# MoE routing inside an attention: shorter VectorE pieces on more tiles, and three batches of tiles for four

## The diff under test

The rates are split into `guess` (first estimate and one Newton step) and `refine` (two more), logits and choose are placed apart, and `place` is split into `own_ranks` and `place`. Each piece of batch 0 gets a step of its own. The batches are 14, 12 and 6 tiles in place of 14, 10, 4 and 4. The scatters of batch 0 go out five, five and four at a time in place of two.

```diff
--- before.py
+++ after.py
@@ -722,26 +722,33 @@
                     dve.wait_ge(stats, i * 3 - 1)
                     dve.nop(nofuse=True)
                     dve.tensor_copy(mv[:, bass.ds(i - 1, 1), :], ag[:].unsqueeze(1)).then_inc(stats, 1)
-                if route and i in RATED:
+                if route and i in GUESSED:
                     dve.wait_ge(stats, i * 3)
-                    route.rates(dve, RATED[i], mv)
+                    route.guess(dve, GUESSED[i], mv)
+                if route and i in REFINED:
+                    route.refine(dve, REFINED[i])
+                if route and i in WEIGHED:
+                    route.logits(dve, WEIGHED[i], mv)
                 if route and i in CHOSEN:
-                    route.logits(dve, CHOSEN[i], mv)
                     route.choose(dve, CHOSEN[i])
                 if route and i in COUNTED:
                     route.rank(dve, COUNTED[i])
+                if route and i in RANKED:
+                    route.own_ranks(dve, RANKED[i])
                 if route and i in PLACED:
                     route.place(dve, PLACED[i])
 
             steps(dve, step)
             if route:
                 dve.wait_ge(stats, TILES * 3)
-                route.rates(dve, LAST_BATCH, mv)
+                route.guess(dve, LAST_BATCH, mv)
+                route.refine(dve, LAST_BATCH)
                 route.logits(dve, LAST_BATCH, mv)
                 route.choose(dve, LAST_BATCH)
                 dve.wait_ge(route.counted, 1)
                 route.take_counts(dve, LAST_BATCH, ps_w)
                 route.rank(dve, LAST_BATCH)
+                route.own_ranks(dve, LAST_BATCH)
                 route.place(dve, LAST_BATCH)
 
 
@@ -1296,14 +1303,17 @@
 ROW = D + 4
 NOBODY = 4 * N
 MEAN, FACTOR, GATE, NUMBER = range(D, ROW)
-BATCHES = ((0, 14), (14, 24), (24, 28), (28, 32))
+BATCHES = ((0, 14), (14, 26), (26, 32))
 LAST_BATCH = len(BATCHES) - 1
 EARLY = 4
-RATED = {15: 0, 25: 1, 28: 2}
-CHOSEN = {16: 0, 26: 1, 29: 2}
-COUNTED = {18: 0, 27: 1, 30: 2}
-PLACED = {19: 0, 28: 1, 30: 2}
-SCATTERED = {**{22 + k: (2 * k, 2 * k + 1) for k in range(7)}, 30: range(14, 28), 31: range(28, 32)}
+GUESSED = {15: 0, 26: 1}
+REFINED = {16: 0, 27: 1}
+WEIGHED = {17: 0, 27: 1}
+CHOSEN = {18: 0, 28: 1}
+COUNTED = {20: 0, 29: 1}
+RANKED = {21: 0, 30: 1}
+PLACED = {22: 0, 30: 1}
+SCATTERED = {25: range(0, 5), 26: range(5, 10), 27: range(10, 14), 30: range(14, 26), 31: range(26, 32)}
 
 
 class Routed:
@@ -1386,7 +1396,7 @@
             last = pe.matmul(ps[:, DC * E8:(DC + 1) * E8], self.ones[:], wq[:, k, D:D + E8], start=(k == 0), stop=(k == DC - 1))
         return last
 
-    def rates(self, dve, b, mv):
+    def guess(self, dve, b, mv):
 
         at = slice(*BATCHES[b])
         scale, va, half, t = self.scale[:, at], self.va[:, at], self.half[:, at], self.t[:, at]
@@ -1394,10 +1404,19 @@
         dve.tensor_scalar(half, va, -0.5, None, ALU.mult)
         self.settle(dve, dve.tensor_scalar(t.bitcast(I32), va.bitcast(I32), 1, None, ALU.logical_shift_right))
         self.settle(dve, dve.tensor_scalar(scale.bitcast(I32), t.bitcast(I32), -1.0, float(0x5F3759DF), ALU.mult, ALU.add))
-        for k in range(3):
-            self.settle(dve, dve.tensor_tensor(t, scale, scale, ALU.mult))
-            self.settle(dve, dve.tensor_tensor(t, t, half, ALU.mult))
-            self.settle(dve, dve.scalar_tensor_tensor(scale, t, 1.5, scale, ALU.add, ALU.mult))
+        self.closer(dve, scale, half, t)
+
+    def closer(self, dve, scale, half, t):
+
+        self.settle(dve, dve.tensor_tensor(t, scale, scale, ALU.mult))
+        self.settle(dve, dve.tensor_tensor(t, t, half, ALU.mult))
+        self.settle(dve, dve.scalar_tensor_tensor(scale, t, 1.5, scale, ALU.add, ALU.mult))
+
+    def refine(self, dve, b):
+
+        at = slice(*BATCHES[b])
+        for k in range(2):
+            self.closer(dve, self.scale[:, at], self.half[:, at], self.t[:, at])
 
     def logits(self, dve, b, mv):
 
@@ -1470,15 +1489,19 @@
         self.settle(dve, dve.tensor_tensor(pos, inc, whole, ALU.subtract))
         self.settle(dve, dve.tensor_tensor(pos, pos, upto, ALU.add))
 
-    def place(self, dve, b):
+    def own_ranks(self, dve, b):
 
         at = slice(*BATCHES[b])
-        pos, rank, keep, slot = self.batch(b, self.pos), self.ranks[:, at], self.keep[:, at], self.slot[:, at]
+        pos, rank = self.batch(b, self.pos), self.ranks[:, at]
         self.settle(dve, dve.tensor_tensor(pos, pos, self.oh[:, at].rearrange("p t e -> p e t"), ALU.mult))
         dve.tensor_tensor(self.rows[:, at, FACTOR], self.scale[:, at], self.gate[:, at], ALU.mult)
         dve.tensor_copy(self.rows[:, at, GATE], self.gate[:, at])
         self.settle(dve, dve.tensor_reduce(rank, pos.rearrange("p e t -> p t e"), AX.X, ALU.add))
 
+    def place(self, dve, b):
+
+        at = slice(*BATCHES[b])
+        rank, keep, slot = self.ranks[:, at], self.keep[:, at], self.slot[:, at]
         self.settle(dve, dve.tensor_scalar(keep, rank, float(CAP), float(NOBODY), ALU.is_ge, ALU.mult))
         self.settle(dve, dve.tensor_tensor(rank, rank, keep, ALU.add))
         self.settle(dve, dve.tensor_scalar(slot, self.first[:, at], float(E8), float(CAP), ALU.add, ALU.mult))
```

## The program it belongs to

```python
x = x + attention0(layernorm(x), ctx, ctx)                # 16 heads of 16, 77 keys
x = x + product_key_experts(layernorm(x), ...)            # top-k of keys, 4096 small experts
x = x + attention1(layernorm(x), ctx, ctx, mask, ...)     # with rotary embedding and a mask
x = x + moe(layernorm(x), ...)                            # x is (4, 1024, 256) float32 throughout

def moe(inputs, Wr, br, W1, b1, W2, b2):                  # E = 8 experts, N = 4096 tokens, C = N // E
    probs = softmax(x @ Wr + br)
    gate, idx = max(probs), argmax(probs)
    mask = one_hot(idx, E)
    pos = (cumsum(mask, axis=0) * mask).astype(int32)     # a token's rank within its expert
    mask = mask * (pos < C)                               # what is over capacity is dropped
    expert_in = einsum('nd,nec->ecd', x, dispatch)        # each token times its gate, into slot pos
    h = relu(einsum('ecd,edf->ecf', expert_in, W1) + b1)
    eo = einsum('ecf,efd->ecd', h, W2) + b2
    return einsum('ecd,nec->nd', eo, combine)             # back to the token, times its gate
```

## The kernel as it stood

| | |
|---|---|
| median of 3 runs | 1807.21 us (1803.8 to 1809.09) |
| profiled execution | 1806.9 us, its span 1805.2 us |
| busy share of the span | TensorE 91%, VectorE 74%, ScalarE 37%, GpSimd 7% |
| first and last residual add of the second attention | 1426.97 and 1701.53 us |
| first operation of the routed experts (VectorE) | 1726.08 us |

### Profiler output for the unedited kernel

How to read it: one execution, slowest core, us unless ns; L and a number is a source line. 1 busy time by engine, 2 the same in 40 slices (tenths; PEclk the granted TensorE clock), 3 DMA queues, 4 the chain that set the end, 5 groups by cost and what they waited for, 6 DMA issues and landing times. The chain is left out here.

```text
span 1805.2 us, 47296 instructions
## 1 busy us (share of the span) xinstructions
PE 1649.3 (91%) x18008; PEld 1383.0 (77%) x18008; DVE 1327.5 (74%) x5035; ACT 675.1 (37%) x1814; POOL 133.4 (7%) x181
## 2 busy tenths in 40 slices
PE   2999995799999999999999999999977899898568
PEld 2899995588888888888788888888866688787445
DVE  5556555978888888888888888888872666777544
ACT  1878882532123123112212311321201677676212
POOL 2000000000000000000000000000002111131334
PEclk7999996899999999999999999999978899999779
DMA  8211113000111121021020000000002122231131
GB/s 275 71 52 57 54 44 131 7 2 2 31 31 20 14 31 32 3 31 31 5 29 26 27 2 26 26 2 13 14 14 52 36 90 78 78 108 53 53 115 59
DMA packets 67365, 82.45 MB, mean 46 GB/s; under 512 B 16315, under 2 KB 59013, under 8 KB 66646
## 3 DMA queue, kind: packets, MB, share of 16 engines
q1 hardware_dynamic: 55286, 58.53, 12.0%
q0 software_dynamic: 7712, 16.88, 3.1%
q10 hardware_dynamic: 4160, 4.19, 0.7%
HBM read 59.32 MB, written 25.30 MB: 47 GB/s over the span
## 5 line engine op out<-in xcount | busy, mean ns | idle before, releaser
L979 PE MATMUL pe_ps_o<-pe_up,pb_hid 128*128 128x256 f32 x2048 | 450.0, 381 | 1.4 <-DVE pb_hid L1221 1.4
L979 PEld LDWEIGHTS pe_ps_o<-pe_up,pb_hid 128*128 128x128 f32 x2048 | 388.8, 191 | 52.9 <-DVE pb_hid L1221 1.6
L1061 ACT ACTIVATE pb_hid<-pe_ps_h,pe_back 128x512 f32<-128x512 f32 x256 | 175.8, 687 | 416.9 <-PE pe_ps_h L956 416.9
L956 PE MATMUL pe_ps_h<-pe_x_hi,pe_down_hi 128*128 128x256 f16 x1024 | 280.9, 274 | 0.9 <-ACT pb_hid L1061 0.8
L956 PE MATMUL pe_ps_h<-pe_x_lo,pe_down_hi 128*128 128x256 f16 x1024 | 279.6, 273 | 0.0
L956 PE MATMUL pe_ps_h<-pe_x_hi,pe_down_lo 128*128 128x256 f16 x1024 | 279.5, 273 | 0.0
L503 ACT ACTIVATE a_pr<-a_ps_s,a_mx 128x77 f32<-128x77 f32 x1024 | 238.4, 344 | 72.3 <-DVE a_mx L574 69.7
L1221 DVE TENSOR_TENSOR pb_hid<-pb_hid,pe_ps_w 128x512 f32<-128x512 f32 x256 | 164.4, 683 | 100.2 <-PE pe_ps_w L969 99.7
L404 PE MATMUL a_ps_v<-a_vals_bd,a_pT 128*128 128x136 f32 (+1 forms) x1280 | 194.8, 284 | 0.6 <-ACT a_pT L495 0.6
L404 PEld LDWEIGHTS a_ps_v<-a_vals_bd,a_pT 128*128 128x128 f32 x1280 | 176.4, 193 | 15.7 <-issue 3.5
L574 DVE TENSOR_REDUCE a_mx<-a_ps_s 128x4 f32<-128x308 f32 x256 | 116.6, 474 | 97.5 <-PE a_ps_s L378 96.9
(11 more groups left out here) (240 smaller groups left out, 2361.0 us busy)
## 6 DMA issues: line engine op xcount, KB each, us to landing
slots_d<-in_blank SPq DMA_DIRECT2D x8, 520.0 KB, 10.3
a_x_all<-in_x ACTq DMA_DIRECT2D x4, 1024.0 KB, 14.8
a_xa<-in_x POOLq DMA_DIRECT2D x32, 128.0 KB, 2.3
a_xr<-in_x SPq DMA_DIRECT2D x32, 128.0 KB, 2.1
pb_hid<-in_down SPq DMA_DIRECT2D x1, 4096.0 KB, 18.2
x<-a_xo SPq DMA_DIRECT2D x32, 128.0 KB, 1.7
pe_x<-x SPq DMA_DIRECT2D x16, 256.0 KB, 7.6
pe_up<-in_up SPq DMA_DIRECT2D x1, 4096.0 KB, 12.5
```

Source lines behind the costliest of these rows:

```text
L956: last = pe.matmul(ps_h[:, g % 2, j, :], w_part[:, c, f, :], x_part[:, p, c, :], start=(c == 0 and n == 0), stop=(c == DC - 1 and n == 2))
L979: last = pe.matmul(ps_o[:, q, :], hid[:, p, f, q * P:(q + 1) * P], up[:, f, :], start=(f == 0), stop=(f == NF - 1))
L1061: act.activation(hid[:, p, 2 * g:2 * g + 2, :], ps_h[:, g % 2], ACT.Gelu, scale=back[:, 0:1]).then_inc(hid_ready, 1)
```

## Forecast, written ahead of the run

TensorE was taken to bound the second attention at 8.19 us a tile, delayed by VectorE's routing pieces. Gains of 2.5 + 8 + 1 less 3.5 make 8 us: 1799 us expected, 1792 to 1804 eight times in ten.

## Measured

The edit saved 0.5% of the run time.

The changed kernel takes 1798.89 us (median of 5 runs, 1797.73 to 1799.89), against 1807.21 us: a ratio of 0.995, 95% interval 0.9939 to 0.996, so 7 to 11 us faster. The forecast was 1799. The traces are of one execution each, 7.2 us apart, while the medians differ by 8.3 us.

The account below looks back on a forecast made before the run.

Parts of the forecast that it names:

- Step 30: In step 30, ranks and placing (2.0 us) replace rank and place (3.16 us): 1 us back.
- What bounds the stretch: Second attention: TensorE limits at 8.19 us a tile; VectorE's routing pieces delay minima, exponentials, then scores; nine waits cost 18.6 us.
- The main term: Before the last interval: batch 2's middle round goes, leaving about 7.6 us of VectorE pieces for 14.0; about 8 us back.
- the mechanism: VectorE's routing pieces precede the next tile's minima; ScalarE's exponentials wait for those, and TensorE's scores for the exponentials.
- Batch 0: Seven pieces for four after tile 14; each new boundary uses 0.4 to 0.7 us slack, perhaps sparing a clock drop: about 2.5 us.
- The later batches: Batches 1 and 2 before the last interval: about 7.6 us of pieces for 14.0, one tally fewer; about 8 us back.
- The tail: Behind the last tile: six-tile chain 0.5 us more, two more scatters 2.5, batch 1's queued scatters up to 1; 3.5 us lost.
- batch 1's twelve scatters: Queued from the end of step 30 (15 us), they just about finish when the last placing does: up to 1 us lost.
- The way in which it could have ended slower: Small pieces each stop TensorE fully and lower its clock; bunched scatters delay loads: 1811 us; slower by over 0.3% given 0.05.

## Afterwards

### Why the prediction was right, and where its terms were off

**The main cause.** The kernel got faster mainly because, behind tile 22, less routing work of VectorE stands between TensorE and its next scores: with three batches in place of four, one whole round of 43 small operations, most of them dependent on the one before, is gone; what that gains there is worth 7.8 us, batch 0's finer pieces 3.4 us, and the larger last batch takes 4.0 us back. VectorE's pieces between the residual adds of tiles 22 and 29 fell from 14.0 to 7.6 us, and that stretch from 74.1 to 66.3 us. Of the round, 25 operations stood there (5.1 us). Step 30, now free of the round's rest, took batch 1's placing (1.8 us) from step 28; no run separates the two. With four batches kept and only batch 0 cut finer, it stayed at 74.1 us. With three batches and batch 0 uncut it took 66.7 us. With four batches and the late pieces cut finer and spread it took 71.8 us. So 5.4 of the 7.8 us came only with the missing round, and 5.0 of them are waits of TensorE (10.9 us with four batches cut finer, 5.9 us in the changed kernel). Cutting batch 1 is not where they come from: with three batches and batch 1 uncut the stretch took 65.6 us.

**What bounds the stretch.** The claim was that TensorE sets 8.19 us per tile and that routing pieces on VectorE reach it through the minima and the exponentials. It held: between the adds of tiles 14 and 29 the time fell by 11.2 us. TensorE's waits for the exponentials fell by 8.1 us there (18.6 to 10.5) and its busy time by 3.1 us at the same work but for one tally, so mostly because its clock was low for less long.

**The sum: 8 us forecast, from 2.5 + 8 + 1 - 3.5.** The two traces show 3.4 + 7.8 + 0 - 4.0 = 7.2 us, the medians 8.3. The main term and the mechanism were right. That the total came out to within 0.2 us is partly luck: a term too small by 0.9 us and three too favourable by 0.2, 1.0 and 0.5 us nearly cancelled, and the rest is the distance between traces and medians.

**Batch 0: about 2.5 us forecast.** The trace shows 3.4 us between the adds of tiles 14 and 22 (75.2 to 71.8), and with that alone (pieces cut, batch 0's scatters in fives) the kernel took 1805.0 us, 1.3 to 4.5 us faster. The forecast put 0.4 to 0.7 us on each boundary, since every piece may hide in a tile's own slack; four whole pieces took 73.3 and 73.7 us at full clock where seven took 71.8, which is 0.5 to 0.6 us. The other 1.5 to 1.9 us of the 3.4 are mostly TensorE's clock, of which the forecast had said only that shorter waits may spare a drop. The profiled execution of the kernel before had 8 us granted at 0.79 (part of them at 1.2 GHz, the rest at 2.4), which is 1.7 us less than full clock gives, after waits of 2.25 and 2.32 us. With the same pieces in the same steps and three batches, waits of 2.03 and 2.33 us left it at 1.00. The length of a wait alone does not decide it: 8 us at 0.79 also came behind 2.02 us (three batches, batch 1 uncut) and 2.08 us (the changed kernel), and full clock behind 2.33 and 2.43 us. What does is not shown, and with one trace of each kernel it is open how often a drop comes. The Trainium skill says, in "TensorE: Matmul & The Clock Gate", Part 1, that the point at which the clock rises in sustained work varies by up to 500 ns either way from run to run; no run here measures that. What differed here is a fall, in the traces of two kernels; that it can come or stay away at like waits (0.79 and 1.00) is shown by these traces alone.

**The later batches: 8 us forecast.** 7.8 us measured, for the reason given: 7.6 us of VectorE work for 14.0, and one tally fewer. 5.8 us of it are waits (11.7 to 5.9 us) and 2.0 us TensorE's busy time (62.0 to 60.0 us), mostly the clock. It was not at full speed in either kernel: before, it fell behind the two longest waits (3.61 and 2.89 us); after, behind the two longest as well (2.08 and 2.40 us). Its mean over the stretch was 0.93 before and 0.95 after.

**Step 30: 1 us forecast, nothing came.** This is the term that failed: it took a shorter piece of VectorE for a shorter tile, without asking whether TensorE was waiting there. The last piece ahead of tile 30's add did shrink, from 3.16 to 1.87 us, but between the adds of tiles 29 and 31 both kernels take 10.5 us. The timelines show where it went, first TensorE's output projection before and after, then VectorE after:

```profile
1696.21 1.06 PE L453 MATMUL a_ps_w<-a_wo,a_yoT 128*128 128x264 f32 x4
1685.30 1.06 PE L453 MATMUL a_ps_w<-a_wo,a_yoT 128*128 128x264 f32 x4
```

```profile
1685.25 0.17 DVE L1509 CAST rd_put<-rd_slot 128x12 uint32<-128x12 f32 x1
1686.50 0.17 DVE L701 TENSOR_TENSOR rd_raw<-a_ps_w,rd_part 128x8 f32<-128x8 f32 x1 [1.07 <-PE a_ps_w L453]
```

The projection starts 5.15 us behind tile 29's add (1691.06 and 1680.15 us) in both kernels, and tile 30's add comes behind it. VectorE now had its piece done 1.1 us earlier and waited those 1.1 us for the projection; before, the longer piece ended just when the projection did, with no wait. There are no more scores to serve at that step, so TensorE set the pace. At full clock the piece's length made no difference either: tile 30 took 6.08 us with four batches and a piece of 3.14 us, and 6.05 us with three batches and one of 1.87 us. The 6.4 to 6.5 us of the kernels before and after come with a reduced clock in the first microsecond behind tile 29's add.

**The tail: 3.5 us forecast, 4.0 measured** (24.6 to 28.6 us from the last add to the experts' first operation). With four batches of which the last had four tiles it was 24.5 us, so the six tiles are the cause. Two more scatters take 2.6 us, where 2.5 was forecast. The chain on six tiles ran 10.24 us against 9.40, 0.8 more where 0.5 was forecast. The rest, 0.6 us, is a later start of the chain behind the last add (0.2 us) and of the first scatter behind the chain (0.4 us); why is not shown. That batch 1's twelve scatters might still be running was feared and did not happen: they ended at 1701.36 us, 1.3 us before the last slot numbers were written at 1702.65. Timeline of GpSimd after, the last of the twelve and the first of the six:

```profile
1700.39 0.97 POOL L1519 DMA_INDIRECT slots_d<-rd_rows,rd_put  x1 [0.30 <-issue]
1703.83 0.97 POOL L1519 DMA_INDIRECT slots_d<-rd_rows,rd_put  x1 [2.47 <-issue]
```

**The way in which it could have ended slower.** It was that short pieces each still stop TensorE for their full length and bring its clock down in more tiles, and that scatters in fives delay loads. At batch 0 neither occurred: the clock stayed at 1.00, the waits at batch 0's first four pieces are 0.57 to 0.91 us for pieces of 1.2 to 1.7 us, and the window of the changed kernel with the most scatters shows TensorE undisturbed (7.93 of 8 us busy, as in windows without scatters) while GpSimd runs eight instructions in place of two (stretch, length, busy us of PE, PEld, DVE, ACT and POOL with their instructions, granted clock, DMA share, GB/s):

```profile
1615.00:1623.00 8.00, 7.93 (x61) 6.88 (x60) 5.59 (x19) 5.75 (x23) 6.46 (x8) 1.00 0.60 177
1623.00:1631.00 8.00, 7.94 (x61) 6.96 (x60) 5.59 (x19) 5.76 (x23) 6.48 (x8) 1.00 0.46 144
```

With batch 0 in four pieces, scatters in twos and in fives left the stretch from tile 22 to 29 the same, 66.71 and 66.74 us.

**What stays open.** Whether three batches beat four batches that are cut as well. Their traces differ by 1.1 us in the span, 5.4 us gained before tile 29 against 4.0 us lost behind tile 31, and 0.4 us lost between them, where the clock was full with four batches and not with three; their ratios to the kernel before (0.995 and 0.9967) have intervals that overlap.

### What to carry to other kernels

Side work that rides in a pipeline's slack is charged by piece: what a piece takes beyond the slack of its own step reaches the limiting engine. Two things shorten it: dropping a round of small dependent operations (larger batches), and cutting pieces, as long as there are undisturbed steps to put them in. Here dropping alone gave a ratio to the kernel before of 0.9972, cutting alone, with all four batches, 0.9967, and both 0.995; the intervals of the first two overlap, so which to do first is not shown. The last batch is different, since nothing hides it: its chain and the transfers behind it are paid in full, and each tile moved into it has a price that can be read before (here 2.0 us a tile for two tiles). Price each gain in its own stretch between fixed marks, and ask at each whether the engine that gets free was the one being waited for.

### What the runs showed of the hardware

The granted clock did not follow the length of the waits. In the kernel before, behind waits of 2.25 and 2.32 us it was 0.79 for a window, and the tiles around it took 11.5 and 9.9 us; behind 2.03 and 2.33 us, with three batches and batch 0 in the same pieces, it was 1.00 and the same tiles took 10.7 and 9.1 us. The same pieces in the same steps thus cost 1.9 us more or less in the two traces, more than any one boundary that was under study; a comparison of two traces at this scale has to look at the clock of each window first.

A chain on VectorE costs nearly the same for 4 tiles as for 6: 9.40 and 10.24 us for its 43 operations, since most start about 0.2 us behind the one before at either width.
